# Soft-rope attention: the causal corners added with the whole 128 by 128 identity instead of 64 by 64 tiles

**Trace summary.** How to read it: one execution, slowest core, us unless ns; L and a number is a source line. 1 busy time by engine, 2 the same in 40 slices (tenths; PEclk the granted TensorE clock), 3 DMA queues, 4 the chain that set the end, 5 groups by cost and what they waited for, 6 DMA issues and landing times. The chain is left out here.

```text
span 1473.5 us, 37864 instructions
## 1 busy us (share of the span) xinstructions
PE 1204.4 (82%) x15917; PEld 644.0 (44%) x15917; DVE 913.7 (62%) x1464; ACT 678.3 (46%) x1054; POOL 587.2 (40%) x659
## 2 busy tenths in 40 slices
PE   3456999999999886187899999999999999999851
PEld 2123333333333332134655555555655665566511
DVE  7477787787867651177666666666556656665216
ACT  3323656556565554043445554555445544554320
POOL 4446346364354110265443354334443444333000
PEclk9767999999999999589999999999999999999975
DMA  1234325244252310411110111101110111011013
GB/s 48 68 63 100 82 59 129 51 90 99 55 113 69 80 22 9 150 33 42 42 49 16 34 48 49 45 13 42 48 49 9 42 49 48 18 26 42 23 61 119
DMA packets 64370, 82.22 MB, mean 56 GB/s; under 512 B 9890, under 2 KB 48076, under 8 KB 63180
## 3 DMA queue, kind: packets, MB, share of 16 engines
q1 hardware_dynamic: 57712, 76.45, 21.1%
q10 hardware_dynamic: 6492, 3.38, 0.8%
HBM read 42.61 MB, written 22.02 MB: 44 GB/s over the span
## 5 line engine op out<-in xcount | busy, mean ns | idle before, releaser
L1491 POOL TENSOR_TENSOR b_W<-b_W,b_rot 128x512 f32<-128x512 f32 x128 | 160.3, 1273 | 337.6 <-DVE b_rot L1418 337.6
L556 DVE TENSOR_REDUCE a_mN<-a_ps 128x2 f32<-128x256 f32 (+3 forms) x256 | 203.0, 818 | 97.8 <-PE a_ps L368 97.3
L677 ACT ACTIVATE a_E<-a_ps 128x768 f32<-128x768 f32 (+1 forms) x192 | 168.9, 880 | 154.2 <-PE a_ps L392 151.8
L406 PE MATMUL a_ps<-a_E,a_v 128*36 128x512 f32 (+3 forms) x1024 | 179.7, 451 | 31.0 <-DVE a_Ot L576 24.7
L1152 PE MATMUL b_ps<-b_w_qkv,b_hT 128*128 128x512 f32 x384 | 186.0, 620 | 6.6 <-DMA b_hT<-xs 5.2
L1417 DVE TENSOR_TENSOR b_W<-b_ps,b_tab 128x512 f32<-128x512 f32 x128 | 87.7, 685 | 154.0 <-ACT b_sq L1294 154.0
L1286 ACT ACTIVATE b_E<-b_ps 128x512 f32<-128x512 f32 x128 | 69.4, 594 | 206.7 <-PE b_ps L1120 206.7
L1454 POOL TENSOR_TENSOR b_W<-b_W,b_rn 128x512 f32<-128x512 f32 x128 | 129.9, 1043 | 2.4
L1081 PE MATMUL b_ps<-b_v_even,b_E 128*64 128x65 f32 x1024 | 78.2, 233 | 37.3 <-DVE b_mN L1368 36.9
L1115 PE MATMUL b_ps<-b_QT,b_KT 64*64 64x128 f32 (+1 forms) x2048 | 106.6, 296 | 0.0
L1152 PEld LDWEIGHTS b_ps<-b_w_qkv,b_hT 128*128 128x128 f32 x384 | 68.8, 193 | 80.4 <-issue 64.1
(11 more groups left out here) (188 smaller groups left out, 2589.8 us busy)
## 6 DMA issues: line engine op xcount, KB each, us to landing
a_Pq<-kept_probs SPq DMA_DIRECT2D x128, 72.0 KB
b_v_even<-b_v SPq DMA_DIRECT2D x16, 520.0 KB, 5.1
b_v_even<-b_v SPq DMA_DIRECT2D x16, 390.0 KB, 6.1
split_rows<-a_s SPq DMA_DIRECT2D x16, 384.0 KB, 2.5
a_q<-split_rows SPq DMA_DIRECT2D x32, 192.0 KB, 4.4
a_k<-split_rows SPq DMA_DIRECT2D x32, 192.0 KB, 5.6
split_rows<-a_s SPq DMA_DIRECT2D x16, 256.0 KB, 2.1
b_xT<-xs SPq DMA_DIRECT2D x16, 256.0 KB, 2.8
```

The source lines that it names most:

```text
L406: last = pe.matmul(ps[64 * e:64 * e + NODES * AUG, PV, P * j:SEQ], v2[:, j, at:at + NODES * AUG], E[g % 2][:, e, E_OFF[j]:E_OFF[j] + E_COL ...
L556: dve.tensor_reduce(mN[G_ % 2][:, i, 2 * pp:2 * pp + 2], ps[:, first:first + 2, off:off + P * i + P], AX_X, ALU.max).then_inc(S["max_sb"], 1)
L677: act.activation(E[g % 2][:, :, CHUNK_OFF[c]:CHUNK_OFF[c] + n], ps[:, S0:S0 + 2, 0:n], ACT.Exp, scale=SCALE_A).then_inc(S["E_sb"], 1)
L1491: pool.tensor_tensor(w, w, r, ALU.add).then_inc(S["add_sb"], 1)
```

**Timings so far.**

| what | value |
|---|---|
| median of 3 runs | 1472.23 us (1471.87 to 1473.0) |
| profiled execution, its own time | 1475.18 us |
| its span | 1473.5 us |
| mean granted TensorE clock | 0.925 |
| TensorE busy over the span | 1204.4 us (82%), 15917 matmuls |
| VectorE busy | 913.7 us (62%) |
| ScalarE busy | 678.3 us (46%) |
| GpSimd busy | 587.2 us (40%) |

**Computes.**

```python
q_r = q * cos_w + rotate_half(q) * sin_w
k_r = k * cos_w + rotate_half(k) * sin_w
node_w = jnp.einsum('bhik,bhjk->bhij', node_probs, node_probs)
scores = jnp.einsum('bhid,bhjd->bhij', q_r, k_r) * SCALE
scores = scores + jnp.log(node_w + 1e-08)
causal = jnp.tril(jnp.ones((S, S), dtype=bool))
scores = jnp.where(causal[None, None], scores, -jnp.inf)
attn = jax.nn.softmax(scores, axis=-1)
out = jnp.einsum('bhij,bhjd->bhid', attn, v)
```

**Patch.** The mask loses its split into halves: it is now one 128 by 128 triangle for either orientation, held on 128 partitions. A new helper `corner` adds it with one product of the 128 by 128 identity per bank. Where two blocks of scores lie in one bank (`MAX_CHUNKS[0]` at columns 0 and 128, `T_CHUNKS[2]` at columns 0 and 256), one product of 256 columns reaches both corners, reading the mask twice through a broadcast access. Per pair there are 12 such products, four of 256 columns and eight of 128, in place of 32 tile products of 64 or 128 columns. All score products of a chunk now come first and its corners last, and the second block of a bank is written with `start=False`.

```diff
--- before.py
+++ after.py
@@ -58,8 +58,7 @@
     c = {}
     c["ident"] = np.eye(P, dtype=np.float32)
     c["ident_b"] = np.eye(P).astype(bf)
-    far = 64 * np.arange(2)[None, :, None] + (np.arange(P) % 64)[:, None, None]
-    near = np.arange(P)[None, None, :]
+    far, near = np.arange(P)[:, None], np.arange(P)[None, :]
     c["mask_a"] = np.stack([np.where(near > far, MASKED, 0), np.where(near < far, MASKED, 0)], 1).astype(bf)
 
 
@@ -177,7 +176,7 @@
             return [sb(f"{name}{u}", shape, dt) for u in range(n)]
 
         ident, ident_b = sb("ident", [P, P]), sb("ident_b", [P, P], BF16)
-        mask = sb("mask", [P, 2, 2, P], BF16)
+        mask = sb("mask", [P, 2, P], BF16)
         node_sums, spread = sb("node_sums", [P, 2, FREQS, 2 * HEADS_A]), sb("spread", [P, 2, P])
         pick = sb("pick", [P, 2, 2, 32])
         centre, mean_w, cols = sb("centre", [P, P]), sb("mean_w", [P, P]), sb("cols", [P, 3])
@@ -340,6 +339,14 @@
 
             @block.tensor
             def _(pe):
+                def corner(bank, offs, kind):
+
+                    o = ps[:, bank, offs[0]:offs[0] + P]
+                    if len(offs) == 2:
+                        o = ps[:, bank, :].rearrange("p (a n) -> p a n", a=2)[:, :, 0:P]
+                    return pe.matmul(o, ident_b[:], bcast_mid(mask[:, kind, :], 1, 2) if len(offs) == 2 else mask[:, kind, :],
+                                     start=False, stop=True, skip_group_check=True)
+
                 def maxima(g, c):
 
                     b, p = divmod(g, PAIRS)
@@ -360,12 +367,9 @@
                                 rows = slice(64 * e, 64 * e + SPLIT_ROWS)
                                 o = ps[64 * half:64 * half + 64, first + e, off:off + n]
                                 pe.matmul(o, q[rows, p, P * i + 64 * half:P * i + 64 * half + 64], k[rows, p, 0:n],
-                                          start=True, stop=False, skip_group_check=True)
-                        for e in TWO:
-                            for half in TWO:
-                                rows = slice(64 * e, 64 * e + 64)
-                                o = ps[64 * half:64 * half + 64, first + e, off + P * i + 64 * half:off + n]
-                                last = pe.matmul(o, ident_b[rows, rows], mask[rows, 0, half, 64 * half:P], start=False, stop=True, skip_group_check=True)
+                                          start=off == 0, stop=False, skip_group_check=True)
+                    for e in TWO:
+                        last = corner(first + e, [off + P * i for i, off in MAX_CHUNKS[c]], 0)
                     last.then_inc(S["s_ps"], 1)
 
                 def scores(g, c):
@@ -384,12 +388,9 @@
                                 rows = slice(64 * e, 64 * e + SPLIT_ROWS + 2)
                                 o = ps[64 * half:64 * half + 64, S0 + e, off:off + n]
                                 pe.matmul(o, k[rows, p, P * j + 64 * half:P * j + 64 * half + 64], q[rows, p, P * j:SEQ],
-                                          start=True, stop=False, skip_group_check=True)
-                        for e in TWO:
-                            for half in TWO:
-                                rows = slice(64 * e, 64 * e + 64)
-                                o = ps[64 * half:64 * half + 64, S0 + e, off:off + 64 * half + 64]
-                                last = pe.matmul(o, ident_b[rows, rows], mask[rows, 1, half, 0:64 * half + 64], start=False, stop=True, skip_group_check=True)
+                                          start=off == 0, stop=False, skip_group_check=True)
+                    for e in TWO:
+                        last = corner(S0 + e, [off for j, off in T_CHUNKS[c]], 1)
                     last.then_inc(S["sT_ps"], 1)
 
                 def weighted(g, c):
```

**Outcome.** Run time went up by 3.3%.

The changed kernel takes 1521.47 us (median of 4 runs, 1519.34 to 1521.9) against 1472.62 us (4 runs) before: a ratio of 1.0326, 95% interval 1.0308 to 1.0344, or 48.9 us more. The profiled execution has a span of 1519.5 us, 46.0 us above the 1473.5 us of before, and a mean granted clock of 0.929 (0.925 before), so the clock is not what changed.

A forecast was written before the change was run, and what follows sets the result against it. The prediction took TensorE's own sequence to bound the first stage. Columns 27 us plus changes of tiling 54 us minus 18 us absorbed gave 63 us more, 1535 us, between 1492 and 1570.

The forecast's parts named there:

- TensorE sets the pace of the first stage: First stage: TensorE, busy about nine tenths of 150 to 550 us, sets the pace; time added to it mostly reaches the end.
- The doubled columns: Corner products: 1024 columns of time a pair become 2048, adding 0.43 us a pair, 27 us for 64 pairs.
- The changes of tiling: TensorE going between tiles and whole array: 7.6 more changes a pair at 0.11 us, 54 us in all.
- The count behind it: Changes per part: two or three before, five after; about 61 more in the 24 parts of eight pairs.
- What is absorbed: TensorE's idle time, much of it waiting for VectorE's product with the queries, shrinks: 18 us taken off.
- The way to the other side: Issuing small products costs; twenty fewer a pair at 0.02 us return 0.4 us, tiling changes free: near 1465 us; faster 0.07.

**Why the prediction came out right, and what it had mis-sized.**

The main cause of the 48.9 us is the change between the 64 by 64 tiling of TensorE and the whole array. The causal corners now stand as whole-array products between tile products, and each such change costs about 0.1 us in which neither a product nor its weight load starts. (A tiling is the division of the array that a product uses: four tiles of 64 by 64, or all of its 128 by 128.) With half of the whole-array corners left out, so that the corners took no more columns than before, the kernel still took 1509.46 us, 35.9 us above the kernel before. The other 12 to 13 us are the doubled columns: with the 64 by 64 corner tiles kept and each issued twice, the kernel took 1485.74 us. In time the two parts add up to the measured difference, 48.1 of 48.9 us. In TensorE's busy time they give 59.0 and 26.2 us, together 85.2, where the changed kernel measured 80.1, so the split is good to some 5 us.

- That TensorE sets the pace of the first stage. This held. VectorE, ScalarE and GpSimd were busy as long as before within 3 us, the attention stretch grew by 46.3 us, which is the difference of the spans (46.0 us) within 0.3 us.
- The doubled columns, put at 27 us of TensorE time. Four 64 by 64 tiles run at once, so 32 small products cost about 1024 columns of time a pair, and 12 whole-array products cost 2048. Measured with each corner tile issued twice: 26.2 us more busy time.
- The changes of tiling, put at 54 us of TensorE time (7.6 more a pair at 0.11 us). Measured with half of the corners left out, so that the columns are those of before: 59.0 us more busy time. The Trainium skill has the rule, in "TensorEngine Tiling (Array Packing)", Key Properties: "Mode switching requires drain". The traces agree that a change of tiling costs time, while no run here shows that it is a drain: in the changed kernel the same two 128-column products take 0.12 us ahead of another whole-array product and 0.22 us ahead of tiles, and a group of 384-column tiles, 0.16 us of columns, takes 0.29 us ahead of a whole-array corner, against 0.17 us in the kernel before, where its corner has its own tiling.
- The count behind it, about 61 added changes in the 24 parts of eight pairs, was right in part by luck. In the traces the first stage has 492 more changes, 61.5 in eight pairs, so 59.0 us are 0.12 us each. But with two or three changes in a part before and five after, as the prediction had it, 61 means that only 11 of the 24 parts had a third one, from a product between the maxima's tiles and the product with the values. By the schedule 17 parts have such a product. The count came out because 5 of these use narrow tiles, with 32 or 16 columns of weights, which are a tiling of their own: such a part has six changes after and gains three, like a part without the product, and only the 12 with whole-array products gain two. That gives 12 x 3 + 12 x 2 = 60.
- The sum of both, 81 us, against 80.1 us of added busy time in the changed kernel.
- What is absorbed, put at 18 us. This term was too small: 80.1 us of added work moved the time by 48.9 us, so 31 us went into idle time (34 us by the two profiled executions). TensorE's wait for VectorE's product with the queries (which gives the bank of the weighted sum back) alone fell from 24.7 us to 5.6 us over the span, 19 us, and its waits for the exponentials and the row maxima lost 7 us more. The prediction named the wait and took only part of it. That is why its 1535 us lies 13.5 us above the measured 1521.47 us, inside its range.
- The way to the other side, that the small products cost their issue, that changes between tilings are free and that the time ends near 1465 us. This fell: 2048 small matmuls more, placed behind like ones, cost 12 to 13 us in all, which is no more than their columns, and 1280 matmuls fewer did not make the kernel faster.

Two further explanations are excluded. The later place of the corners in their chunk costs nothing: with the tiles kept and moved there, the kernel took 1473.4 us beside 1473.57 us. The whole-array products are not dear by themselves, by wide weights or by their form: with all of them kept, but the corners of two chunks placed one behind the other, so that 338 changes fall away, 5.3 a pair, the kernel took 1500.61 us, some 21 us less than the changed one, and TensorE's busy time fell by 34.8 us. That is 0.10 us for each of the 338. All three counts agree: at 0.11 us a change, an estimate between 0.10 and 0.12, and 26.2 us for the columns, the changed kernel should have 80 us more busy time than the kernel before, and the one with the corners of two chunks together, which has 154 more changes than before, 43 us; measured are 80.1 and 45.3 us.

What stays open is how the 0.1 us divides. Behind a change the weight load of the next product starts together with the product, where within one tiling it started ahead, by 0.06 us behind a whole-array corner and by 0.22 us for a corner tile of the kernel before. Whether the time is all waiting for the array to empty, or partly this exposed load, no run here separates.

**What to carry to other kernels.**

Before merging small tile products into one big product, count time as columns with all concurrent tiles taken together, not as instructions: four 64 by 64 products at once took the time of one, while the two whole-array products that replaced them took the time of two. Then count the changes of tiling that the new order makes and price each from the trace, by the starts of groups on either side of a boundary; here each cost about 0.1 us, the time of two 128-column products. Where both shapes are needed, put those of one shape side by side, and expect part of the added time to vanish in waits that the engine already had: here, with TensorE busy nine tenths of the stage, 31 of 80.1 us did.

**What was not expected of the hardware.**

- How much of the added work is absorbed even by the engine that sets the pace: 31 of 80.1 us with the change, and about half of 26.2 us with each corner tile issued twice.
- How little issuing costs. The kernel with 2048 more matmuls added 26.2 us of busy time for them, 13 ns each: a group of four takes 51 ns, about the time of 128 columns in the timeline before (0.05 us).
